# Causal attention in a fused layer: second score pass in four row tiles and four PSUM banks

## The chip, the cores and the metric

The kernel runs on one NeuronCore of a Trainium2 chip. The metric is the device time of one execution in microseconds (us); the table below gives three runs and one profiled execution. About 0.3% of the time, 1.6 us, is what a measurement of this kernel can tell from no change.

## The reference

The input x has two sequences of 1024 tokens with 128 features. It is layer-normalised to xn; the result is x plus a gated linear recurrence on xn plus a transformer block on xn. The recurrence branch and the expert layer are the same in both kernels. The part that is changed is the causal attention with 16 heads of size 4:

```python
xn = _layernorm(x, axis=-1)
x = x + _L0_attn_ref(xn, ...) + _L0_ffn_ref(xn, ...)
# in _L0_ffn_ref, with b, s, H, HD = 2, 1024, 16, 4:
h = _rmsnorm(x, g1)
c = h @ w_down
q = _rope(split(c @ wq), pos)
k = _rope(split(c @ wk), pos)
v = split(c @ wv)
scores = jnp.einsum('bhqd,bhkd->bhqk', q, k) / jnp.sqrt(jnp.float32(HD))
causal = jnp.tril(jnp.ones((s, s), bool))
scores = jnp.where(causal, scores, -jnp.inf)
attn = jax.nn.softmax(scores, axis=-1)
o = jnp.einsum('bhqk,bhkd->bhqd', attn, v).transpose(0, 2, 1, 3).reshape(b, s, L)
x = x + o @ w_up
# then: top-2 of 8 experts on _rmsnorm(x, g2), silu(t w1) * (t w3), w2, gated sum
```

## The kernel before

The 2048 tokens are cut into four chunks n of 512; chunks 0 and 1 are the first sequence, 2 and 3 the second. Heads are taken in groups of four (`GH`). A unit u is one chunk with one group of heads, so there are 16 units, and u = 4n + g. In an odd chunk a query sees the 512 keys of the chunk before and, causally, its own; in an even chunk only its own. Each head has 32 rows of SBUF: q and k are stored as sums of bf16 parts, with slots that carry the maximum of the row.

A unit goes through two passes over the scores.

**First pass, "fill".** Queries are in the partitions. PE writes the scores of one tile of 128 queries against its keys into one of two buffers `s1[0]`, `s1[1]` of two PSUM banks each (1024 columns), the causal mask being added by one more small matmul (L959). DVE takes the negated row maximum out of it with one TENSOR_REDUCE into `negm` (L743). In an odd chunk there are 16 fills a unit, one for each tile t and head j, with 512 + 128(t+1) columns (L954 the chunk before, L957 the own part); in an even chunk 6 fills, with 2 or 4 heads in one buffer. Fills of unit u+1 are issued among the steps of unit u. When a unit's fills are reduced, POOL splits the maximum in four short instructions ("m"), PE transposes the queries with it (L969, "q2T") and ACT copies them to `q2T`.

**Second pass, "step".** Keys are in the partitions: for a tile kt of 128 keys and its w = 512, 384, 256 or 128 queries PE writes transposed scores (L983), ACT takes the exponential into `P` (L607), POOL zeroes the triangle on the diagonal (L515), and PE multiplies by the values into `pv` (L1001), the four heads of a tile kt side by side in 32 output rows each. The four heads' P of one kt are a quad; `P` holds two quads. An odd unit has 8 quads (w = 512 five times, then 384, 256, 128), an even unit four (512, 384, 256, 128). There are two one-bank buffers `s2[0]`, `s2[1]`, and one step fills one of them: one head at w = 512 or 384, two heads at 256, four at 128. So a quad of w = 512 is four steps and four exponentials. Each score matmul uses all 128 rows, since `kpad` holds zeros in the rows of the other heads.

After a unit's last quad DVE copies `pv` to `pvs` (L748), PE transposes it (L1010, "oT"), and DVE divides (L755, L758). Between the units lie a chunk's prologue (normalisation, projections, rope, splits) and the work behind a chunk's attention (projection up, router, gates). The experts follow the last unit; their first step or two (`EARLY`, "moe_h", L1063 to L1065) are put inside it.

The order on every engine comes from one list, `plan()`: each event has a due time worked out from constants (`UNIT_US`, `LEAD`, `PV_LAG`, ...) and the list is sorted by it. Every engine runs its own instructions in this order and waits on semaphores: a fill for `s1_free` of the fill two before, a step for `exp_done` of the step two before, the exponential for `s2_full` and `pv_done`, a pv for `exp_done` and `mask_done`. An engine that waits holds up all that stands behind it.

## Time and profile before

| | us |
|---|---|
| median of 3 runs | 524.76 |
| the three runs | 524.64, 524.76, 525.90 |
| profiled execution, time | 523.57 |
| profiled execution, span of the core | 521.7 |
| PE busy (matmuls) | 451.0 (86%) |
| DVE busy | 334.0 (64%) |
| ACT busy | 259.9 (50%) |
| POOL busy | 220.0 (42%) |

The units follow each other from about 48 us to 349 us of the span; the copy of `q2T` that opens the unit starts at 81.0 for unit 3, 95.6 for unit 4, 118.6 for unit 5, 153.2 for unit 6, 177.8 for unit 7, 203.2 for unit 8, 256.9 for unit 12, 278.7 for unit 13, 304.4 for unit 14 and 325.6 for unit 15. The rest, to 521.7, is the experts and the recurrence. A matmul's row in the trace is its latency: matmuls overlap, so the distance between the starts tells what one costs in a stream. "Idle before" is the idle time of an engine ahead of an instruction, with what ended it.

### The profile page before, as it was taken

To read this page: it belongs to the slowest core of one execution; us is meant where nothing else is said; L and a number is where in the kernel's file an instruction comes from. 1 tells how busy PE (TensorE), PEld (TensorE's weight loads), DVE (VectorE), ACT (ScalarE), POOL (GpSimd) and SP (SyncE) were. 2 spreads that over 40 slices of the span, in tenths; PEclk is the share of its full clock that TensorE was granted. 3 is DMA by queue.
4 is the path that set the end of the run, shared out by engine and by line. 5 is a ranking of instruction groups with operands and counts; after the bars stand their busy time and mean duration, and the time that the engine had idled before them with its cause. 6 is when DMAs were issued, how large, how long until landed. Compare 5 with 4: busy or idle time off the path is not lost.

```text
span 521.7 us, 7531 instructions
## 1 busy us (share of the span) xinstructions
PE 451.0 (86%) x2725; PEld 236.7 (45%) x2758; DVE 334.0 (64%) x569; ACT 259.9 (50%) x458; POOL 220.0 (42%) x292
## 2 busy tenths in 40 slices
PE   3465997998889889987899899889998998998996
PEld 2343543434343334553334343235565665665563
DVE  2857679896958675679997877014683653553463
ACT  2112765675576657753577567763623423423421
POOL 6513353357420422352203122036475485476464
PEclk9978999999999999999999999999999999999999
DMA  3062100000001000100004000031004003000000
GB/s 97 0 200 104 41 3 0 1 1 1 1 1 42 0 3 0 43 2 0 3 1 162 1 1 1 3 119 43 0 1 182 1 0 162 21 1 0 21 0 20
DMA packets 9155, 16.75 MB, mean 32 GB/s; under 512 B 1504, under 2 KB 8352, under 8 KB 8352
## 3 DMA queue, kind: packets, MB, share of 16 engines
q1 hardware_dynamic: 8016, 16.06, 9.1%
q8 instruction: 22, 0.36, 0.3%
q10 hardware_dynamic: 1104, 0.22, 0.2%
q14 instruction: 13, 0.11, 0.1%
HBM read 13.06 MB, written 1.11 MB: 27 GB/s over the span
## 4 chain that ended last, share of the span: by engine, by line
PE 64%; DVE 16%; ACT 10%; issue 4%; POOL 3%; DMA 1%; SPq 0%; ACTq 0%; POOLq 0%; DVEq 0%
PE pv L1001 12%; PE s L983 9%; PE pv L1075 9%; DVE negm L743 8%; ACT P L607 6%; PE s L1063 5%; PE s L1065 5%; PE s L1064 5%; PE s L957 5%; PE s L954 3%; ACT qkT L581 2%; PE s L959 2%; PE misc L1010 1%; PE misc L925 1%; PE misc L1081 1%
## 5 line engine op out<-in xcount | busy, mean ns | idle before, releaser
L607 ACT ACTIVATE P<-s 128x512 f32<-128x512 f32 (+1 forms) x304 | 165.9, 574 | 94.0 <-PE s L983 91.0
L743 DVE TENSOR_REDUCE negm<-s 128x1 f32<-128x640 f32 (+6 forms) x176 | 176.8, 1026 | 50.4 <-PE s L959 48.9
L541 POOL TENSOR_TENSOR gated_sb<-silu_sb,gate_all 128x512 f32<-128x512 f32 x64 | 84.5, 1324 | 60.9 <-ACT silu_sb L632 49.0
L983 PE MATMUL s<-q2T,kpad_words 128*128 128x512 bf16 (+3 forms) x367 | 101.7, 326 | 6.7 <-ACT P L607 4.2
L515 POOL TENSOR_SCALAR_AFFINE_SELECT P<-P 128x512 f32<-128x512 f32 x64 | 41.2, 645 | 145.1 <-ACT P L607 145.1
L1001 PE MATMUL pv<-P,vaug 128*32 128x512 f32 (+3 forms) x768 | 81.8, 498 | 4.5 <-POOL P L515 3.9
L632 ACT ACTIVATE silu_sb<-s 128x512 f32<-128x512 f32 x64 | 38.2, 599 | 92.0 <-PE s L1065 91.5
L957 PE MATMUL s<-kpad_words,qkT 128*128 128x128 bf16 (+3 forms) x254 | 69.7, 308 | 6.9 <-DVE negm L743 5.1
L1063 PE MATMUL s<-t_hi,w_hi 128*128 128x512 f32 x128 | 73.0, 571 | 0.0
L1075 PE MATMUL pv<-hid,w_sb 128*128 128x512 f32 x128 | 66.9, 605 | 7.0 <-ACT pvs L638 4.1
L983 PEld LDWEIGHTS s<-q2T,kpad_words 128*128 128x128 bf16 x384 | 32.5, 98 | 72.5 <-ACT P L607 59.4
L848 DVE TENSOR_TENSOR hid<-gated_sb,s 128x512 f32<-128x512 f32 x64 | 42.8, 681 | 34.6 <-POOL gated_sb L541 34.6
L959 PE MATMUL s<-msk,idh 128*128 128x128 bf16 x256 | 54.1, 225 | 1.1 <-DVE negm L743 1.0
L1065 PE MATMUL s<-t_hi,w_lo 128*128 128x512 f32 x128 | 50.5, 395 | 0.0
L954 PE MATMUL s<-kpad_words,qkT 128*128 128x512 bf16 x114 | 43.6, 382 | 7.8 <-DVE negm L743 6.8
L1064 PE MATMUL s<-t_lo,w_hi 128*128 128x512 f32 x128 | 50.0, 391 | 0.0
L957 PEld LDWEIGHTS s<-kpad_words,qkT 128*128 128x128 bf16 x256 | 25.8, 101 | 23.3 <-issue 8.4
L959 PEld LDWEIGHTS s<-msk,idh 128*128 128x128 bf16 x256 | 25.9, 101 | 18.0 <-issue 0.9
L1075 PEld LDWEIGHTS pv<-hid,w_sb 128*128 128x128 f32 x128 | 22.4, 188 | 21.1 <-DVE hid L848 9.1
L1064 PEld LDWEIGHTS s<-t_lo,w_hi 128*128 128x128 f32 x128 | 24.2, 189 | 15.9 <-issue 12.9
L1063 PEld LDWEIGHTS s<-t_hi,w_hi 128*128 128x128 f32 x128 | 24.1, 188 | 15.8 <-issue 13.0
L748 DVE COPY pvs<-pv 128x512 f32<-128x512 f32 x16 | 11.0, 685 | 24.8 <-PE pv L1001 24.8
(164 smaller groups left out, 462.1 us busy)
## 6 DMA issues: line engine op xcount, KB each, us to landing
gate_all<-gate_rows SPq DMA_DIRECT2D x4, 2048.0 KB, 7.3
kpad_words<-qkT SPq DMA_DIRECT2D x16, 128.0 KB, 2.5
kpad_words<-in_w SPq DMA_DIRECT2D x1, 2048.0 KB, 7.7
xin<-in_x SPq DMA_DIRECT2D x4, 256.0 KB, 4.6
w_sb<-in_w SPq DMA_DIRECT2D x1, 1024.0 KB, 9.6
out<-rec SPq DMA_DIRECT2D x2, 256.0 KB, 2.3
out<-A SPq DMA_DIRECT2D x2, 256.0 KB, 2.4
W_sb<-in_W SPq DMA_DIRECT2D x1, 128.0 KB, 9.4
```

Source lines behind the costliest of these rows:

```text
L541: pool.tensor_tensor(gated_sb[:, e % 2], silu_sb[:, e % 2], gate_all[:, n % 2, k // 2, :], ALU.mult)\
L607: act.activation(P[:, quad % 2, heads[0]:heads[-1] + 1, 0:w], s2[s % 2][:, 0:w * len(heads)].rearrange("p (j q) -> p j q", q=w), ACT.Exp, ...
L743: dve.tensor_reduce(negm[:, u % 2, t, heads[0]:heads[-1] + 1], src, axis=AX.X, op=ALU.max, negate=True).then_inc(s1_free, 1)
L954: pe.matmul(s1[f % 2][:, base:base + CHUNK], q, kpad[KPART[n - 1]][:, GH * g + j, :], start=True, stop=True)
L957: pe.matmul(s1[f % 2][:, base:base + own], q, kpad[KPART[n]][:, GH * g + j, 0:own], start=True, stop=False)
L959: last = pe.matmul(s1[f % 2][:, base + own - 128:base + own], idh[:, :], msk[:, :], start=False, stop=True)
L983: last = pe.matmul(s2[s % 2][:, w * i:w * (i + 1)], part[:, GH * g + j, 128 * (kt % TILES):128 * (kt % TILES + 1)], q2T[:, u % 2, CHUNK - ...
L1001: last = pe.matmul(pv[32 * j:32 * (j + 1), CHUNK - w:CHUNK], vaug[:, TILES * (n - n % 2) + kt, col:col + 32], P[:, quad % 2, j, 0:w], star ...
L1063: pe.matmul(dst, w_hi[:, c], t_hi[:, n, :], start=True, stop=False)
L1064: pe.matmul(dst, w_hi[:, c], t_lo[:, n, :], start=False, stop=False)
L1065: pe.matmul(dst, w_lo[:, c], t_hi[:, n, :], start=False, stop=True).then_inc(full, 1)
L1075: pe.matmul(pv[:, :], w2_sb[:, k, :], hid[:, s % HID_BUFS], start=(k == 0), stop=(k == STEPS_MOE - 1)).then_inc(y_done, 1)
```

## The change

In the second pass a step is now a whole quad. `s2` becomes one buffer of four banks; head j of the group goes to bank j. Its matmul takes only the 32 rows that hold the head, of `kpad` and of `q2T`, so the four matmuls of a step sit in four row tiles of the PE array. One exponential covers the four heads (128 x 4w). There is one such buffer, so the step of a quad waits for the exponential of the quad before it (`exp_done` of `quad`, where it was two steps back).

The banks come from the first pass: `s1[0]` and `s1[1]` have one bank each. In an odd chunk a fill is now either the 512 columns of the chunk before (`piece` 0, one head) or the own part (`piece` 1, with four heads for t = 0, two for t = 1, one for t = 2 and 3): 27 fills where there were 16. An even chunk has 11 where there were 6. Each piece has its own maximum in `negm`, and for odd chunks a new DVE instruction joins the two (`m_joined`) before POOL's four.

The constants of the order are changed: `UNIT_US`, `FILL_COST`, `STEP_COST`, the lag of pv behind its step (`PV_LAG` 0.01, 0.5 for masked quads), and `EARLY` is 1. For the experts `h1` and `h3` use the banks of `s1` and of `s2`, still three pairs.

```diff
-EARLY = 2
+EARLY = 1
...
+    out = [(t, [j], 0) for t in range(TILES) for j in range(GH)] if n % 2 else []
+    for t in range(TILES):
+        per = (4, 2, 1, 1)[t]
+        out += [(t, list(range(j, j + per)), 1) for j in range(0, GH, per)]
+    return sorted(out, key=lambda f: (f[0], f[2], f[1]))
...
-UNIT_US = [10.21, 22.65, 9.69, 21.25]
+UNIT_US = [10.0, 20.5, 9.7, 20.0]
...
-        s1 = [ctx.enter_context(nc.psum_tensor(f"s1_{i}", [128, 1024], fp32)) for i in range(2)]
-        s2 = [ctx.enter_context(nc.psum_tensor(f"s2_{i}", [128, CHUNK], fp32)) for i in range(2)]
+        s1 = [ctx.enter_context(nc.psum_tensor(f"s1_{i}", [128, CHUNK], fp32)) for i in range(2)]
+        s2 = ctx.enter_context(nc.psum_tensor("s2", [128, GH, CHUNK], fp32))
...
-                    act.activation(P[:, quad % 2, heads[0]:heads[-1] + 1, 0:w],
-                                   s2[s % 2][:, 0:w * len(heads)].rearrange("p (j q) -> p j q", q=w),
-                                   ACT.Exp, scale=0.5).then_inc(exp_done, 1)
+                    act.activation(P[:, quad % 2, :, 0:w], s2[:, :, 0:w], ACT.Exp, scale=0.5).then_inc(exp_done, 1)
...
+                elif event == "m" and UNITS[at[0]][0] % 2:
+
+                    u, = at
+                    dve.wait_ge(s1_free, FILLS_TO[u])
+                    dve.tensor_tensor(negm[:, u % 2, 1], negm[:, u % 2, 1], negm[:, u % 2, 0], ALU.min)\
+                        .then_inc(m_joined, 1)
...
-                    if s >= 2:
-                        pe.wait_ge(exp_done, s - 1)
+                    if quad:
+                        pe.wait_ge(exp_done, quad)
                     part = kpad[KPART[n - n % 2 + kt // TILES]]
...
+                    for j in range(GH):
+                        rows = slice(32 * j, 32 * j + 32)
+                        last = pe.matmul(s2[:, j, 0:w],
+                                         part[rows, GH * g + j, 128 * (kt % TILES):128 * (kt % TILES + 1)],
+                                         q2T[rows, u % 2, CHUNK - w:CHUNK], start=True, stop=True)
                     last.then_inc(s2_full, 1)
```

PE, unit 14, one quad of w = 512 before the change: from one pv to the next. `s1_0`, `s1_1` are the first-pass buffers, `s2_0`, `s2_1` those of the second pass.

```order
L1001 MATMUL pv<-P,vaug 32x512 x4
L983 MATMUL s2_0<-q2T,kpad_words 128x512
L954 MATMUL s1_0<-kpad_words,qkT 128x512
L957 MATMUL s1_0<-kpad_words,qkT 128x512
L959 MATMUL s1_0<-msk,idh 128x128
L983 MATMUL s2_1<-q2T,kpad_words 128x512
L983 MATMUL s2_0<-q2T,kpad_words 128x512
L954 MATMUL s1_1<-kpad_words,qkT 128x512
L957 MATMUL s1_1<-kpad_words,qkT 128x512
L959 MATMUL s1_1<-msk,idh 128x128
L983 MATMUL s2_1<-q2T,kpad_words 128x512
L1001 MATMUL pv<-P,vaug 32x512 x4
```

Two fills lie between two pvs, and the score matmuls are spread among them. The same engine and unit after the change, from one step to the next (L992 is now the score matmul, L961 the fill of the chunk before, L1009 the pv):

```order
L992 MATMUL s2<-q2T,kpad_words 128x512 x4
L1009 MATMUL pv<-P,vaug 32x512 x4
L961 MATMUL s1_0<-kpad_words,qkT 128x512
L961 MATMUL s1_1<-kpad_words,qkT 128x512
L961 MATMUL s1_0<-kpad_words,qkT 128x512
L961 MATMUL s1_1<-kpad_words,qkT 128x512
L992 MATMUL s2<-q2T,kpad_words 128x512 x4
```

The step and its pv stand together, and four fills, two for each buffer, follow in a row. In the last part of unit 14, behind the last fill of unit 15, PE now has:

```order
L992 MATMUL s2<-q2T,kpad_words 128x384 x4
L1009 MATMUL pv<-P,vaug 32x512 x4
L992 MATMUL s2<-q2T,kpad_words 128x256 x4
L1009 MATMUL pv<-P,vaug 32x384 x4
L977 MATMUL misc<-idh,qst 128x128 x4
L992 MATMUL s2<-q2T,kpad_words 128x128 x4
```

Steps and pvs alternate with no fills between them, as they do through unit 15.

## Rows read from the trace of the kernel before

**Rows 1.** Stretches: length; busy PE, PEld, DVE, ACT, POOL; granted clock, DMA share, GB/s.

```profile
36.00:177.80 141.80, 121.21 (x916) 55.92 (x930) 114.06 (x179) 83.45 (x151) 55.83 (x95) 0.98 0.08 27
203.20:325.60 122.40, 111.35 (x879) 51.67 (x885) 97.37 (x141) 77.92 (x145) 31.95 (x64) 1.00 0.07 23
36.00:48.10 12.10, 6.88 (x42) 4.04 (x42) 11.07 (x17) 0.03 (x1) 5.09 (x9) 0.80 0.54 222
81.00:95.60 14.60, 12.06 (x91) 5.22 (x92) 12.97 (x15) 7.21 (x13) 5.28 (x11) 1.00 0.00 1
177.80:203.20 25.40, 22.39 (x162) 9.55 (x161) 16.03 (x30) 15.75 (x31) 7.51 (x13) 1.00 0.01 1
256.80:278.70 21.90, 21.46 (x159) 8.40 (x153) 19.01 (x29) 15.68 (x31) 3.50 (x8) 1.00 0.07 18
304.40:325.60 21.20, 20.30 (x146) 7.49 (x140) 16.16 (x27) 15.31 (x30) 3.56 (x8) 1.00 0.00 1
325.60:349.20 23.60, 19.81 (x135) 6.97 (x133) 1.23 (x4) 16.99 (x33) 3.82 (x6) 1.00 0.05 13
```

**Rows 2.** DVE, 36 to 325.6 us: what it waited for, us, times, longest.

```profile
DVE negm L743 <- PE s L959: 48.6, 59, 2.6
```

**Rows 3.** Groups by shape: count, busy us, mean ns of one, idle before it.

```profile
L607 ACT ACTIVATE P<-s 128x512 f32<-128x512 f32 x240 | 136.0, 596 | 74.9 <-PE s L983 72.3 <-remote 0.4
...
L743 DVE TENSOR_REDUCE negm<-s 128x1 f32<-128x1024 f32 x32 | 38.2, 1215 | 3.6 <-PE s L959 3.6
...
L607 ACT ACTIVATE P<-s 128x384 f32<-128x384 f32 x64 | 30.0, 491 | 19.2 <-PE s L983 18.7
...
L743 DVE TENSOR_REDUCE negm<-s 128x1 f32<-128x640 f32 x32 | 25.6, 819 | 12.0 <-PE s L959 12.0
...
L743 DVE TENSOR_REDUCE negm<-s 128x4 f32<-128x512 f32 x8 | 5.5, 690 | 2.8 <-PE s L959 2.1 <-POOL qst L500 0.6
...
L755 DVE RECIPROCAL rden<-misc 128x16 f32<-128x16 f32 x16 | 4.1, 254 | 5.3 <-PE misc L1010 5.0
```

**Rows 4.** Timeline, unit 14, one quad: start, us, engine, instruction, idle before it.

```profile
314.41 1.06 PE L1001 MATMUL pv<-P,vaug 128*32 128x512 f32 x8
...
315.63 0.38 PE L954 MATMUL s<-kpad_words,qkT 128*128 128x512 bf16 x1
...
315.83 2.38 ACT L607 ACTIVATE P<-s 128x512 f32<-128x512 f32 x4 [0.72 <-PE s L983]
315.85 0.38 PE L957 MATMUL s<-kpad_words,qkT 128*128 128x512 bf16 x1
...
316.06 0.22 PE L959 MATMUL s<-msk,idh 128*128 128x128 bf16 x1
...
317.20 0.38 PE L983 MATMUL s<-q2T,kpad_words 128*128 128x512 bf16 x1
...
317.51 1.07 PE L1001 MATMUL pv<-P,vaug 128*32 128x512 f32 x8
318.50 0.10 PEld L983 LDWEIGHTS s<-q2T,kpad_words 128*128 128x128 bf16 x1 [0.84 <-ACT P L607]
...
319.16 0.22 PE L959 MATMUL s<-msk,idh 128*128 128x128 bf16 x1
...
319.42 1.23 DVE L743 TENSOR_REDUCE negm<-s 128x1 f32<-128x1024 f32 x1 [0.41 <-PE s L959]
```

**Rows 5.** Timeline, unit 15 and the first expert steps.

```profile
327.53 3.33 ACT L607 ACTIVATE P<-s 128x512 f32<-128x512 f32 x6 [0.78 <-PE s L983]
...
338.21 0.58 PE L1063 MATMUL s<-t_hi,w_hi 128*128 128x512 f32 x1
...
339.54 0.40 PE L1065 MATMUL s<-t_hi,w_lo 128*128 128x512 f32 x1
...
347.22 0.60 ACT L607 ACTIVATE P<-s 128x512 f32<-128x512 f32 x1 [0.37 <-PE s L983]
...
349.89 0.66 PE L1010 MATMUL misc<-idf,pvs 128*128 128x128 f32 x4 [0.81 <-DVE pvs L748]
```

More of the change, by code:

```diff
@@ L121, in plan @@
         closed = start[u] - LEAD[n]
-        spread = shares([FILL_COST + len(heads) * (CHUNK * (n % 2) + 128 * (t + 1)) for t, heads, _ in fills])
+        spread = shares([FILL_COST + width(f) for f in fills])
         for k, f in enumerate(fills):
@@ L126, in plan @@
         add(start[u] - Q2T_AHEAD, "q2T", u)
-        spread = shares([STEP_COST + w * len(heads) for _, heads, w in steps])
-        for k, (kt, heads, w) in enumerate(steps):
+        spread = shares([STEP_COST + w * GH for _, w in steps])
+        for kt, w in steps:
             us = UNIT_US[n]
-            add(start[u] + us * spread[k], "step", u, k, kt, heads, w)
-            if heads[0] == 0 and (kt or u):
-                lag = [j for j, s in enumerate(steps) if s[0] == kt][-1]
-                after = start[u] + us * (spread[lag] + PV_LAG / len(steps))
+            add(start[u] + us * spread[kt], "step", u, kt, w)
+            if kt or u:
+                lag = PV_LAG_MASKED if kt > TILES * (n % 2) or not kt else PV_LAG
+                after = start[u] + us * (spread[kt] + lag / len(steps))
                 add(after, "pv", u if kt else u - 1,
@@ L991, in _ @@
                     quad, r = before(QUADS_TO, u) + kt, kt - TILES * (n % 2)
[L992 to L993 removed]
+                    pe.wait_ge(exp_done, quad + 1)
                     if r >= 0:
```

111 lines of the change are left out of this document (51 added, 60 removed).

## The prediction, made before the result was known

> **What bounds the kernel now.** I read the busy time by stretch first, then the waits of DVE, then the timeline of one unit, and compare units, because the whole-span shares mix the attention with the experts (from 349 us on the work is the same but for its first step). In the attention two engines are close to full: in unit 14 PE's matmuls cover 20.3 of 21.2 us and DVE 16.2; in unit 12 it is 21.5 and 19.0 of 21.9; in unit 3 DVE is busy 12.97 of 14.6 us, 89% [rows 1]. Over 36 to 325.6 us without unit 7, DVE is busy 114.1 + 97.4 = 211.4 of 264.2 us, 80%, and its main wait is for fills, 48.6 us [rows 1, 2]. ACT has room: 15.3 of 21.2 in unit 14. Unit 15 has no fills and lasts as long as the others (23.6), so there the loop of steps, exponentials and pv alone sets the time.
>
> The timeline of unit 14 shows that loop. From one pv to the next it is 317.51 - 314.41 = 3.10 us; in it ACT runs four exponentials in 2.38 and idles 0.72 behind pv, and DVE makes two reductions of 1.2 and idles up to 0.4 [rows 4]. PE spends 0.99 on the pv (317.51 to the next weight load at 318.50) and 0.31 from the last score matmul to the pv, where two matmuls of one kind are 0.22 apart (315.63, 315.85) [rows 4]: changing the form of the tiles costs 0.09. The other way the 0.99 holds it.
>
> **What the change removes.** ACT: an exponential costs 596 ns at 512 columns and 491 at 384 [rows 3], so 0.82 ns a column and 0.18 us fixed; 128x2048 takes 1.86 against 4 x 0.596 = 2.38, a gain of 0.53, and the same at w = 384, 0.18 at 256, none at 128. That is 3.4 us an odd unit and 1.2 an even one, 37 in all, but on an engine that mostly waits. PE: if four row tiles run side by side, a w = 512 step costs 0.22 instead of 0.88 in the stream. The trace has no row tiles. The nearest row is the pv, four column tiles: eight records fit into 1.07 us though the scores' single 512-column matmul takes 0.38 [rows 4], so tiles do overlap. I take one matmul (0.39) for a step, and for the other end no overlap, 3 x 0.22 more; starts 0.05 apart by weight loads would add 0.16. The Trainium skill, TensorE: Matmul & The Clock Gate, section "Measured speedup vs the span model", gives 3.07x for four row tiles at 512 columns. By it a step takes 4 x 0.38 / 3.07 = 0.50, an estimate, or 0.11 more on each of 48 quads of w = 512, 5 us; no row here shows it.
>
> **What it adds.** DVE: a reduction is 819 ns at 640 columns and 1215 at 1024, so 1.03 ns a column and 0.16 us fixed; the 512-column row, 690 ns, fits [rows 3]. The columns stay the same, the instructions grow from 16 to 27 an odd unit: 11 x 0.16 = 1.76, and the join, priced between 0.18 and the 254 ns of a 128x16 reciprocal, at 0.25 [rows 3]. That makes 2.0 us for each of eight odd sets of fills and 5 x 0.16 = 0.8 for each of eight even ones, 22 us on the engine with the least room. POOL's "m" waits for the join, but PE comes to the transposes only one step and one or two pvs after the last fill (3.5 us against 0.3 + 1.5), so this I cost at nothing; without that cover it would be 0.3 us a unit.
>
> **The cover of the fills**, which decides. Take the w = 512 quad of the new order: step, pv, four fills. Let DVE end a reduction at T and so free a bank. PE issues the last of the four fills at T + 0.05 (the way PE to DVE is 0.04: the mask matmul ends at 319.38, DVE starts at 319.42 [rows 4]; I take the same the other way). The step starts 0.31 later, the pv 0.34 after it, the next fill 0.99 after that, and it is in PSUM 0.43 later: T + 2.12. DVE had two 0.69 us reductions from T on, 1.38, and idles 0.74. So the quad takes 4 x 0.69 + 0.74 = 3.50 us, against 3.10 now. Before, each bank pair held 1.2 us of work and only one score matmul and the pv came between fills; now the banks hold half, and PE in its fixed order passes them a block of 1.3 us. ACT, at 1.86 + 0.5 a quad, is not the limit. The Trainium skill, TensorEngine Tiling (Array Packing), section "PSUM Bottleneck", warns that tiling speeds up TensorE and leaves the evacuation of PSUM as it was, and that this can become the limit; the two reductions per bank pair above are such a case, made worse by smaller banks.
>
> **Sum, unit by unit.** Unit 12 after: 27 reductions 18.0, pv copy 0.68, two short divisions 0.48 and the join 0.25 make 19.4 of DVE; idle is 0.74 in two quads of four full fills, 0.8 in a third, 1.1 where the transposes lie between the fills, which replaces one of them, and 1.5 in the four narrow or mixed quads, 4.1 together: 23.5 against 21.9, +1.6. Unit 14, whose last part has no fills: 21.8 against 21.2, +0.6. Units 4, 5, 6 and 13 carry prologue or router work on DVE that can lie in the new idle time; between 0 and 2.0 I take +1.0 each, +4.0. Units 3 and 11, even steps with odd fills and DVE at 89%: the 2.0 in full, +4.0. The six other even units gain a shorter chain and pay 0.8 of DVE: -0.3 each, -1.8. Unit 7, few fills (DVE 16.0 of 25.4): 5 x 0.6, less for places where the prologue's projections hold PE, -2.5. Unit 15: now 20.3 us from the first exponential to the end of the last (327.53 to 347.82 [rows 5]); after, five quads of 1.86 + 0.54, then 1.98, 1.56 and 0.6, and about 1.1 where an expert step holds PE, 17.2: -3.1. One expert step is no longer inside unit 15: 339.54 - 338.21 = 1.33 and a last matmul, 1.4 us; 0.8 of PE's idle time ahead of 349.89 can hold part [rows 5], so +0.9. Total 1.6 + 0.6 + 4.0 + 4.0 - 1.8 - 2.5 - 3.1 + 0.9 = **+3.7 us**. A cross-check: DVE without unit 7 becomes 211.4 + 8 x 2.0 + 7 x 0.8 = 233.0 us; 264.2 + 8.4 = 272.6 makes that 85% busy, between unit 14 now (76%) and unit 12 (87%).
>
> The profiled run is 523.57, the median 524.76, 1.2 higher; 524.76 + 3.7 = 528.5.
>
> **Rivals.** (1) *Faster: DVE becomes truly full.* If the reaction times are shorter or the idle 0.74 falls where other DVE work lies, DVE could be 90% busy, as in unit 3 now: 233.0 / 0.90 = 258.9, -5.3, with -2.5, -3.1 and +0.9: -10.0, 514.8; at 92% it is 509. For it: PE gives up 0.66 us a wide quad and is now the busiest engine. Against: the order puts step and pv in one block. Chance 0.28. (2) *Slower: the row tiles start apart or drain.* With 0.16 to 0.3 us more in a step on 96 quads, in the block that DVE waits for, 10 to 15 us on top: 538 to 544. It decides once a step takes over 0.5 us. Chance 0.15. (3) *No overlap of row tiles:* 0.66 more a wide quad, 4.2 an odd unit and 1.6 an even one, three quarters on the path: +35, 563. Against it stands the pv's overlap. Chance 0.05. (4) *A wash*, 524.8: the gains on ACT and PE and the price on DVE hide in each other's idle time. Chance 0.10. (5) *The clock.* The granted clock is 1.00 in the rows of the units, but 0.80 in 36 to 48 us, where PE is busy 6.9 of 12.1 us [rows 1]; PE in the new order waits about 0.9 of 3.5 us. If the lower level came for 20 us, with 15 us of PE work in them, that would double: up to +15, 543. Chance 0.02. **My forecast**, the coupled loop at 523 to 534, has 0.40.
>
> **Numbers.** Range 512 to 541: it leaves out half of rival 1's fast tail, part of rival 2 and rival 3. Faster by over 0.3% (1.6 us, what a measurement can tell): 0.28 and 0.04 of the forecast's own spread, 0.32. Same: 0.10 + 0.03 = 0.13. Slower: 0.55.
>
> **What would show it.** Right: in units 12 and 14 idle time of DVE of 0.6 to 0.9 us before the first reduction behind each wide pv, ended by the fill L961; the fills' reductions at 0.69; exponentials 128x2048 at 1.86; four score matmuls within 0.45 us; unit 15 shorter by 3 us; ACT idle most of 1 us a quad. Wrong: unit 12 at 21 us or less with DVE over 90% busy (rival 1); a step from first to last matmul of over 0.5 us (rivals 2, 3); a clock below 1.00.

## The result and the profile after

The changed kernel takes 550.1 us (median of 4 runs, 548.4 to 553.1) against 524.7 of the kernel before, a ratio of 1.0485 [1.0434, 1.0536]: 25.4 us slower. The forecast was 528.5 with a range of 512 to 541, so the sign, to which it gave 0.55, was right and the size was far off. The profiled run took 548.41 us; its span is 546.7 where it was 521.7, 25.0 more.

First the page of the changed kernel: busy time by engine, the granted clock in 40 slices of 13.7 us, and the chain that ended last, by engine and by line.

```profile
PE 436.6 (80%) x2730; PEld 213.6 (39%) x2758; DVE 342.8 (63%) x705; ACT 235.8 (43%) x250; POOL 219.5 (40%) x292
...
PEclk9778999999979898869999989979999999999999
...
PE 53%; DVE 25%; ACT 9%; issue 6%; POOL 4%; DMA 1%; another core or an unknown queue 1%; SPq 0%; ACTq 0%; POOLq 0%; DVEq 0%
DVE negm L745 15%; PE pv L1083 9%; PE pv L1009 9%; ACT P L613 5%; PE s L1071 5%; PE s L1073 5%; PE s L1072 5%; PE s L965 5%; PE s L992 3%; PE s L961 3%; PE s L967 2%; ACT qkT L587 2%; PE misc L933 1%; PE misc L944 1%; PE misc L1089 1%
```

Two things to see. The reductions (`negm`, L745) make 15% of the chain where they made 8%, and DVE as a whole 25 where it was 16. And the clock is below its full level in slices after the first six, where the kernel before had none. That is a resource of which the rows of before showed nothing past 50 us.

Next the groups by shape, with count, busy us, mean ns of one, and the idle time before them with its releasers.

```profile
L745 DVE TENSOR_REDUCE negm<-s 128x1 f32<-128x512 f32 x192 | 125.0, 685 | 34.2 <-PE s L961 15.0 <-PE s L967 13.9 <-remote 4.7
L613 ACT ACTIVATE P<-s 128x2048 f32<-128x2048 f32 x48 | 90.1, 1877 | 48.5 <-PE s L992 48.3
...
L965 PE MATMUL s<-kpad_words,qkT 128*128 128x512 bf16 x55 | 23.3, 437 | 17.0 <-DVE negm L745 16.4
...
L992 PE MATMUL s<-q2T,kpad_words 32*128 32x512 bf16 x192 | 19.4, 393 | 5.1 <-ACT P L613 3.9 <-DVE negm L745 0.8
```

The prices of single operations came out as forecast: a reduction of 512 columns 685 ns, the exponential of 128x2048 1877 ns (1.86 forecast). What is new is the time that PE waits for reductions before fills: 38.8 us over all forms of L965 and L961 (16.4 of it in the row above), where it was 11.9 in the kernel before. PE waits for DVE and DVE waits for PE: 50.4 us of idle time before its reductions became 61.8.

The timeline of unit 14, two quads and what stands around them (start, us, engine, instruction, idle before it):

```profile
332.48 1.89 DVE L745 TENSOR_REDUCE negm<-s 128x1 f32<-128x512 f32 x3 [0.36 <-PE s L961]
...
334.15 0.39 PE L992 MATMUL s<-q2T,kpad_words 32*128 32x512 bf16 x4
...
334.48 1.06 PE L1009 MATMUL pv<-P,vaug 128*32 128x512 f32 x8
334.60 1.88 ACT L613 ACTIVATE P<-s 128x2048 f32<-128x2048 f32 x1 [1.54 <-PE s L992]
335.47 0.34 PE L965 MATMUL s<-kpad_words,qkT 128*128 128x384 bf16 x1
...
335.90 0.56 DVE L745 TENSOR_REDUCE negm<-s 128x1 f32<-128x384 f32 x1 [0.83 <-PE s L967]
...
337.73 0.40 PE L992 MATMUL s<-q2T,kpad_words 32*128 32x512 bf16 x4
...
338.06 1.06 PE L1009 MATMUL pv<-P,vaug 128*32 128x512 f32 x8
...
339.28 0.38 PE L961 MATMUL s<-kpad_words,qkT 128*128 128x512 bf16 x1 [0.16 <-issue]
339.48 1.29 DVE L745 TENSOR_REDUCE negm<-s 128x1 f32<-128x512 f32 x2 [0.87 <-remote]
340.23 0.39 PE L961 MATMUL s<-kpad_words,qkT 128*128 128x512 bf16 x1 [0.57 <-DVE negm L745]
...
341.15 0.40 PE L992 MATMUL s<-q2T,kpad_words 32*128 32x512 bf16 x4
```

This is the coupled loop of the forecast, at full clock: DVE idles 0.83 and 0.87 us behind the block of step and pv (0.74 forecast), and the quad with four fills of 512 columns, the one that was forecast, takes 341.15 - 337.73 = 3.42 us (3.50 forecast; 3.10 in [rows 4]). The one before it, whose fills have 384 columns, takes 3.58. The four row tiles stand beside each other: four matmuls in 0.39 to 0.40 us, where one takes 0.38 [rows 4]. The row on L992 says the same of all 192 of them: the mean is that of one matmul.

Then the stretches of units 9, 12, 14 and 15 (length; busy PE, PEld, DVE, ACT, POOL; granted clock, DMA share, GB/s), to be held against [rows 1]:

```profile
224.82:244.62 19.80, 15.80 (x129) 8.78 (x130) 8.82 (x16) 9.89 (x11) 6.72 (x12) 0.74 0.13 27
275.73:298.76 23.03, 18.91 (x151) 5.96 (x152) 19.09 (x40) 12.60 (x11) 3.42 (x8) 1.00 0.01 1
326.69:349.71 23.02, 17.22 (x142) 5.28 (x140) 17.40 (x36) 12.94 (x9) 3.36 (x8) 1.00 0.00 1
349.71:373.60 23.89, 17.35 (x128) 5.19 (x125) 1.68 (x7) 15.14 (x13) 3.25 (x6) 0.79 0.05 12
```

Units 12 and 14 are 1.1 and 1.8 us longer at a clock of 1.00. Unit 9 takes 19.8 us where it took 10.7, at a mean clock of 0.74, and unit 15, for which a gain of 3 us was forecast, has gained nothing at 0.79. Where the clock falls, the same instruction costs more. This is PE and DVE just ahead of unit 9:

```profile
211.44 0.72 DVE L718 CAST qst<-A 128x512 bf16<-128x512 f32 x1
...
212.02 0.43 PE L1009 MATMUL pv<-P,vaug 128*32 128x128 f32 x8
212.07 0.81 DVE L719 CAST qst<-A 128x256 bf16<-128x256 f32 x1
...
214.22 0.83 DVE L725 TENSOR_TENSOR qst<-A,qst 128x256 bf16<-128x256 f32 x1
...
214.97 1.14 DVE L745 TENSOR_REDUCE negm<-s 128x1 f32<-128x384 f32 x2
215.57 0.61 PE L965 MATMUL s<-kpad_words,qkT 128*128 128x512 bf16 x1 [3.12 <-DVE negm L745]
...
219.41 1.83 PE L1009 MATMUL pv<-P,vaug 128*32 128x512 f32 x8
```

DVE has the prologue of the next chunk in its queue (L715 to L725) in front of two reductions; both one-bank buffers are full, and PE stands still for 3.12 us. What it runs afterwards is at the lower of the two levels, 1.2 in place of 2.4 GHz: the fill takes 0.61 us and not 0.39, the pv 1.83 and not 1.06. Summed over slices of 10 us from 50 us on, (1 - granted clock) x time is 22.1 us in the changed kernel and 0.9 in the kernel before. I call this the lost clock below. The last slices reach past the end of the span, which puts 0.7 to 1.1 us into each of these sums; within the span they are 21.1 and 0.0.

Unit 9 itself, the largest single loss, shows no wait for a reduction. PE has 135 matmuls in it where the kernel before had 101, so part of its 9.1 us is work that now falls into it. It waits for ACT's small copies, one of them behind a long exponential, and from 232 to 240 us its clock is 0.50:

```profile
227.43 1.88 ACT L613 ACTIVATE P<-s 128x2048 f32<-128x2048 f32 x1 [0.15 <-PE s L992]
...
229.21 0.58 ACT L587 ACTIVATE oT<-misc 64x512 f32<-64x512 f32 x1
...
229.93 0.38 PE L944 MATMUL misc<-idh,qst 128*128 128x128 bf16 x4 [1.73 <-ACT oT L587]
...
233.86 2.07 PE L1032 MATMUL misc<-wup_sb,oT 64*128 64x128 f32 x8 [1.11 <-ACT qkT L587]
```

From the first unit's transposes to the last exponential PE waits 35.0 us for reductions in the changed kernel and 7.9 in the kernel before; for ACT's small copies 9.7 and 5.2; and for POOL's splitting of the maximum, ahead of the transposes, 5.4 and 0. Most of the new waiting is for reductions, but not all of it.

The intervals from one unit's transposes (`q2T` on PE) to the next, in us; the last four columns are experiments told below:

| unit | before | after | first pass alone, 2 banks | 4 banks | after + idle matmuls | after, plan and lag |
|---|---|---|---|---|---|---|
| 0, 1, 2 | 32.9 | 32.9 | 34.4 | 33.1 | 32.9 | 33.2 |
| 3 | 14.6 | 16.4 | 15.6 | 15.5 | 16.4 | 16.5 |
| 4, 5, 6 | 81.7 | 88.5 | 86.3 | 81.1 | 87.1 | 87.4 |
| 7 | 25.7 | 23.3 | 24.7 | 24.4 | 23.1 | 27.4 |
| 8 | 12.8 | 14.6 | 12.8 | 12.9 | 13.1 | 12.4 |
| 9 | 10.7 | 19.8 | 11.6 | 11.6 | 17.3 | 12.3 |
| 10, 11 | 30.2 | 31.1 | 31.5 | 28.3 | 33.6 | 35.3 |
| 12 | 21.8 | 23.2 | 24.1 | 21.7 | 23.2 | 22.2 |
| 13 | 25.7 | 27.9 | 26.4 | 25.2 | 26.5 | 25.8 |
| 14 | 20.9 | 23.0 | 22.6 | 20.9 | 23.0 | 20.7 |
| 15, to its last exponential | 23.2 | 23.0 | 23.2 | 23.2 | 20.6 | 19.8 |
| lost clock | 0.9 | 22.1 | 2.2 | 2.0 | 5.0 | 16.8 |

### The profile page after: what moved, and what is told of

It reads as the page before. It is cut to its first block, busy times and chain, and to the rows that moved or that the text cites. A ratio compares the mean times of both kernels' runs of the same rounds, so it can differ in the third digit from the quotient of the medians.

```text
span 546.7 us, 7472 instructions
## 1 busy us (share of the span) xinstructions
PE 436.6 (80%) x2730; PEld 213.6 (39%) x2758; DVE 342.8 (63%) x705; ACT 235.8 (43%) x250; POOL 219.5 (40%) x292
## 4 chain that ended last, share of the span: by engine, by line
PE 53%; DVE 25%; ACT 9%; issue 6%; POOL 4%; DMA 1%; another core or an unknown queue 1%; SPq 0%; ACTq 0%; POOLq 0%; DVEq 0%
DVE negm L745 15%; PE pv L1083 9%; PE pv L1009 9%; ACT P L613 5%; PE s L1071 5%; PE s L1073 5%; PE s L1072 5%; PE s L965 5%; PE s L992 3%; PE s L961 3%; PE s L967 2%; ACT qkT L587 2%; PE misc L933 1%; PE misc L944 1%; PE misc L1089 1%
## 5 line engine op out<-in xcount | busy, mean ns | idle before, releaser
L745 DVE TENSOR_REDUCE negm<-s 128x1 f32<-128x512 f32 (+3 forms) x304 | 189.8, 657 | 61.8 <-PE s L967 40.9
L613 ACT ACTIVATE P<-s 128x2048 f32<-128x2048 f32 (+1 forms) x96 | 139.2, 1450 | 128.3 <-PE s L992 128.2
L1009 PE MATMUL pv<-P,vaug 128*32 128x512 f32 (+3 forms) x768 | 88.3, 533 | 3.0 <-POOL P L521 2.8
L965 PE MATMUL s<-kpad_words,qkT 128*128 128x128 bf16 (+3 forms) x247 | 69.3, 324 | 26.5 <-DVE negm L745 24.8
L965 PEld LDWEIGHTS s<-kpad_words,qkT 128*128 128x128 bf16 x256 | 25.8, 102 | 81.9 <-DVE negm L745 68.6
L967 PE MATMUL s<-msk,idh 128*128 128x128 bf16 x256 | 52.7, 233 | 1.2 <-issue 0.5
L961 PE MATMUL s<-kpad_words,qkT 128*128 128x512 bf16 x109 | 40.4, 392 | 15.4 <-DVE negm L745 14.0
L1072 PE MATMUL s<-t_lo,w_hi 128*128 128x512 f32 x128 | 50.4, 394 | 0.0
L992 PE MATMUL s<-q2T,kpad_words 32*128 32x512 bf16 (+3 forms) x384 | 34.1, 345 | 7.2 <-ACT P L613 5.5
L1071 PEld LDWEIGHTS s<-t_hi,w_hi 128*128 128x128 f32 x128 | 24.3, 190 | 17.7 <-issue 14.8
L961 PEld LDWEIGHTS s<-kpad_words,qkT 128*128 128x128 bf16 x128 | 11.4, 97 | 49.8 <-DVE negm L745 44.6
L1072 PEld LDWEIGHTS s<-t_lo,w_hi 128*128 128x128 f32 x128 | 24.5, 191 | 15.9 <-issue 12.9
L1083 PEld LDWEIGHTS pv<-hid,w_sb 128*128 128x128 f32 x128 | 22.4, 188 | 21.1 <-DVE hid L856 9.1
L967 PEld LDWEIGHTS s<-msk,idh 128*128 128x128 bf16 x256 | 26.5, 103 | 1.6 <-issue 1.2
L1073 PEld LDWEIGHTS s<-t_hi,w_lo 128*128 128x128 f32 x128 | 24.3, 190 | 5.7
```

Of the source, the lines that this page charges most:

```text
L613: act.activation(P[:, quad % 2, :, 0:w], s2[:, :, 0:w], ACT.Exp, scale=0.5).then_inc(exp_done, 1)
L745: dve.tensor_reduce(negm[:, u % 2, piece, t, heads[0]:heads[-1] + 1], src, axis=AX.X, op=ALU.max, negate=True).then_inc(s1_free, 1)
L961: last = pe.matmul(s1[f % 2][:, :], q, kpad[KPART[n - 1]][:, GH * g + j, :], start=True, stop=True)
L965: pe.matmul(s1[f % 2][:, base:base + own], q, kpad[KPART[n]][:, GH * g + j, 0:own], start=True, stop=False)
L967: last = pe.matmul(s1[f % 2][:, base + own - 128:base + own], idh[:, :], msk[:, :], start=False, stop=True)
L992: last = pe.matmul(s2[:, j, 0:w], part[rows, GH * g + j, 128 * (kt % TILES):128 * (kt % TILES + 1)], q2T[rows, u % 2, CHUNK - w:CHUNK], st ...
```

## The experiments

At the start there were three theories for the 25 us. **Coupling**: the loop of the forecast, PE's block in front of two small buffers. **Clock**: PE's longer waits bring the lower level, which lengthens what follows. **Long exponential**: one instruction of 1.88 us holds the score banks and ACT's small copies. Ratios are to the kernel before, run on the same chip.

### 1. The first pass alone

The kernel before, with only the first pass of the change, in the first halves of its two buffers:

```diff
-    if n % 2 == 0:
-        return [(0, [0, 1, 2, 3], 128), (1, [0, 1, 2, 3], 256), (2, [0, 1], 512), (2, [2, 3], 512),
...
+    out = [(t, [j], 0) for t in range(TILES) for j in range(GH)] if n % 2 else []
...
-FILL_COST = 373.9
+FILL_COST = 150.0
...
+                    dve.tensor_tensor(negm[:, u % 2, 1], negm[:, u % 2, 1], negm[:, u % 2, 0], ALU.min)\
+                        .then_inc(m_joined, 1)
```

> Edit: the kernel before, with only the first pass of the change: fills of at most 512 columns in the first half of each of its two buffers (the second half stays unused), a reduction and a maximum for each chunk, the join of the maxima, 28 and 11 fills a unit in place of 16 and 6. The second pass stays that of the kernel before: two-bank ring of steps, exponentials of 512 columns, pv behind two fills. DVE theory (more and shorter reductions, one bank less ahead): DVE's work grows by 0.16 us for each added reduction, about 12 us for all odd units and 5 for the even ones, of which the forecast put about half on the path: 530 to 540 us, i.e. a third to a half of the 25 us. Second-pass theory (the block of step and pv, and the long exponentials that hold ACT's small copies): the first pass alone costs little, 523 to 529 us. Clock theory: if PE waits more for DVE, the granted clock falls below 0.99 after 50 us and the time goes above 540 us.

537.9 us, 1.0270 [1.0227, 1.0313]: 13.4 us, half of the loss, and with hardly any clock lost after 50 us (2.2). This half is not the clock and not the second pass. It is spread over the table: 0.7 to 2.3 us in each unit that runs beside the fills of an odd one (3 to 6 and 11 to 14), 0 to 1.2 in units 0 to 2 and 8 to 10, while unit 7 gained 1.0.

### 2. How many banks the first pass has

The same kernel, with the four halves of its two buffers as a ring of four one-bank buffers, and then of three:

```diff
+        ring = [s1[i % 2][:, CHUNK * (i // 2):CHUNK * (i // 2 + 1)] for i in range(4)]
...
-                    if f >= 2:
-                        pe.wait_ge(s1_free, f - 1)
+                    if f >= 4:
+                        pe.wait_ge(s1_free, f - 3)
```

> Edit: the kernel before with the first pass of the change (fills of at most 512 columns, a maximum for each chunk, the join), but in a ring of four one-bank buffers, the halves of its two, in place of two. With two it took 537.9 us, 13.4 more than before. Depth theory (PE and DVE hand over one bank at a time, so DVE waits out PE's blocks): most of the 13.4 us goes, 525 to 530 us. Work theory (220 more reductions' fixed parts and the joins, some 9 to 19 us of DVE work): 534 to 538 us, DVE's idle time before reductions unchanged.

> Edit: the kernel before with the changed first pass in a ring of three one-bank buffers (two gave 537.9 us, four gave 520.6). Depth theory: DVE reduces a bank in 0.69 us and PE's longest block between two fills (step or pv and what stands beside it) is 1.1 to 1.5 us, so two banks ahead cover nearly all of it: 521 to 526 us, most of the gain by the third bank. If depth counted in equal parts: 528 to 531 us.

Two banks 537.9, three 526.6 (1.0035 [1.0011, 1.0059]), four 520.6 us (0.9911 [0.9896, 0.9926]). The added reductions and the join are the same in all three, so their work is not what costs: with four banks the changed first pass is 4.5 us **faster** than the old one. The third bank brings 11.3 us and the fourth 6.0; the result for three lies between my two ranges, nearer to the first, and the one for four is below both, 4.4 us under the range of the depth theory. (The expectation counts 220 more reductions; there are 128 more, 304 in place of 176.) What moves is the wait of PE for a reduction. The waits of PE before fills from 60 to 325 us (engine, tile, line; for whom; us, times, longest): first the kernel with two banks, then with three, then with four.

```profile
PE s L973 <- DVE negm L753: 9.2, 24, 1.3
PE s L969 <- DVE negm L753: 6.5, 17, 0.8
```

```profile
PE s L974 <- DVE negm L754: 5.1, 11, 1.3
PE s L970 <- DVE negm L754: 2.2, 4, 0.7
```

```profile
PE s L974 <- DVE negm L754: 2.7, 8, 0.8
PE s L970 <- DVE negm L754: 1.1, 3, 0.7
```

15.7, 7.3 and 3.8 us: 8.4 less for the third bank and 3.5 for the fourth, three quarters and over half of the 11.3 and 6.0 us of time. In the kernel before it is 7.9, in the changed kernel 29.0.

### 3. The block of step and pv

The changed kernel with the pv planned half a quad behind its step, so that fills lie between:

```diff
-PV_LAG = 0.01
+PV_LAG = 0.5
```

> Edit: the changed kernel, with a value product (pv) planned half a quad after the score step instead of right behind it, so that one to three fills of the first pass lie between step and pv; no work is added or taken away. Coupling theory: PE's block in front of a bank shrinks from 1.45 us to two blocks of 0.4 and 1.07 us, DVE's idle time for each wide quad falls from 0.74 to about 0.4 us, units 12 and 14 shorten from 23.0 us each by 1 to 2.5 us and the kernel goes to 530 to 540 us. If the long exponential or the prologue's work on DVE sets the quad, the order inside it is worth nothing: 547 to 552 us. Clock theory: units 12 and 14 (full clock already) change by less than 1 us; a gain comes, if at all, out of the stretches at the lower clock.

544.7 us, 1.040 [1.036, 1.044]: 5.4 less, above the range that I gave the coupling theory. Unit 14 did what that theory says, 21.3 in place of 23.0; unit 12 gained only 0.7 (22.5). Over the table, units 12 to 14 gain 4.5 us, unit 15, where the order has no fills, 3.7, and units 10 and 11 lose 5.4. The clock lost stays 22, but it has moved: unit 15 now runs at 1.00, and from its first long exponential to the end of the last it takes 17.1 us where the changed kernel takes 20.9. From its timeline of unit 14, one block is now two:

```profile
333.83 1.07 PE L1009 MATMUL pv<-P,vaug 128*32 128x512 f32 x8
334.83 0.60 PE L961 MATMUL s<-kpad_words,qkT 128*128 128x512 bf16 x2
335.26 0.69 DVE L745 TENSOR_REDUCE negm<-s 128x1 f32<-128x512 f32 x1 [0.55 <-PE s L961]
335.37 0.40 PE L992 MATMUL s<-q2T,kpad_words 32*128 32x512 bf16 x4
```

DVE idles 0.55 behind the pv, not 0.85.

### 4. The planned unit times

```diff
-UNIT_US = [10.0, 20.5, 9.7, 20.0]
+UNIT_US = [10.21, 22.65, 9.69, 21.25]
```

> Edit: the changed kernel with the four planned unit times of the kernel before (10.21, 22.65, 9.69, 21.25 in place of 10.0, 20.5, 9.7, 20.0 us). The prologue, posted work and weight splits have absolute places in the plan, so shorter units let the third chunk's split fall 9 us later relative to the units, in front of the fills of unit 9, where PE waited 3.1 us for DVE. Plan theory: that wait goes, unit 9 falls from 19.8 to 11 to 15 us, the kernel to 540 to 546 us. If the collision only moves to another unit: 547 to 553 us, with the long unit elsewhere. Coupling and clock theory in the pure form (place of the prologue of no matter): 548 to 552 us and the same 22 us of lost clock.

> Edit: the changed kernel with both the planned unit times of the kernel before and the value product half a quad behind its step. The second alone gave 544.7 us (5.4 less than the changed kernel). If the two are independent: 544.7 less what the plan alone gives, 535 to 541 us. If both gain from the same waits (the granted clock): no better than the better of the two, 541 to 546 us.

The plan alone gives 549.9 us, no difference from 550.1 that can be told, with runs from 546.6 to 555.4: unit 9 falls to 12.3, but unit 7 rises by 5.9 and unit 10 by 4.7. The collision has moved, as the second reading said. The time fits the third reading too, but not its lost clock of 22 us: it is 15.5 within the span. Unit 15, at a clock of 1.00, again takes 17.1 us. These are units 7 and 10 of that kernel, in the columns of the stretches above:

```profile
190.10:219.40 29.30, 22.00 (x162) 8.26 (x162) 16.74 (x38) 13.21 (x10) 7.83 (x13) 0.89 0.00 1
244.10:264.40 20.30, 17.28 (x109) 7.18 (x106) 14.27 (x28) 6.24 (x7) 5.13 (x10) 0.66 0.01 1
```

Together with the lag it gives 537.7 us, 1.0247 [1.0215, 1.0278]: 12.4 less, where the two singly gave 0.2 (with that scatter) and 5.4. They are hardly independent, and I can't say which collision the pair avoids that neither avoids alone. What it does say: reordered like this, the changed second pass costs as much as the old one with the same first pass (537.9). Two constants of the order undo as much as the second half of the loss; what the row tiles and the long exponential save on their engines does not show in the time of either kernel. It is not a clean equality: unit 15 is 3.4 us shorter than with the old second pass, units 10 and 11 are 3.8 longer, and the clock lost is still 16.8.

### 5. The clock

Idle matmuls, whose results nobody reads, laid into the places where PE waits for over 1 us, and four before each of five steps of unit 15:

```diff
+            WARM = {("fill", 6, 22): 3, ("fill", 6, 23): 5, ("fill", 9, 8): 13, ("fill", 11, 10): 5, ("fill", 14, 25): 5,
...
+                for _ in range(idle):
+                    pe.matmul(bank_i, idh[:, :], kpad[KPART[seen_n]][:, 0, :], start=True, stop=True)
```

> Edit: the changed kernel, with idle matmuls (128x512, results never read) put into the program at the twelve places where PE waited over 1 us between 140 and 320 us, 3 to 13 each, about as long as the wait was, and four of them before each of five steps of the last unit, where PE waited 1 us a quad; nothing else moves. They add some 90 matmuls, about 20 us of PE work, all laid into waits. Clock theory: the stretches at the lower clock behind those waits (148 to 156, 186 to 190, 214 to 221, 231 to 241, 319 to 323, 354 to 371 us) go to full clock, the clock lost after 50 us falls from 22 to under 8 us, unit 9 takes 11 to 14 us in place of 19.8, the last unit's second pass 17.5 to 19 in place of 20.9, the whole 535 to 543 us. If the lower clock is only seen where PE has nothing to do anyway and costs nothing: 549 to 556 us with the clock back at 0.98 or more. If PE is not released earlier and idle matmuls outlast their waits: above 553 us.

544.0 us, 1.0373 [1.0341, 1.0405], 1.0 above the range of the clock theory: 93 matmuls of added work make the kernel 6.1 us faster, with the clock lost at 5.0 in place of 22.1. Nothing else was moved, so the clock has a price. Unit 15 shows it cleanest, since no fills and no reductions are in it. The exponentials of its last three quads in the changed kernel, and then with the idle matmuls:

```profile
364.57 1.45 ACT L613 ACTIVATE P<-s 128x1536 f32<-128x1536 f32 x1 [0.46 <-PE s L992]
370.14 1.02 ACT L613 ACTIVATE P<-s 128x1024 f32<-128x1024 f32 x1 [4.12 <-PE s L992]
371.65 0.60 ACT L613 ACTIVATE P<-s 128x512 f32<-128x512 f32 x1 [0.48 <-PE s L992]
```

```profile
360.12 1.45 ACT L613 ACTIVATE P<-s 128x1536 f32<-128x1536 f32 x1 [0.45 <-PE s L1011]
363.44 1.02 ACT L613 ACTIVATE P<-s 128x1024 f32<-128x1024 f32 x1 [1.87 <-PE s L1011]
364.81 0.60 ACT L613 ACTIVATE P<-s 128x512 f32<-128x512 f32 x1 [0.34 <-PE s L1011]
```

Between the first two lies a pv and the expert step: ACT waits 4.12 us for them at the lower level and 1.87 at the full one. From the first exponential to the end of the last, unit 15 takes 20.9 us in the one and 18.5 in the other (20.3 in the kernel before). But the clock is not half of the loss: unit 9 fell from 19.8 to 17.3 only, above the 11 to 14 that the clock theory gave it, and 17 us of clock given back were worth 6. That 6 is net of the idle matmuls, which have a price of their own: unit 15 takes 18.5 us with them, but 17.1 in the kernels of experiments 3 and 4 (plan alone), where its clock is 1.00 without any.

> Edit: the changed kernel with the planned unit times of the kernel before and the value product half a quad behind its step (537.7 us, 16.8 us of clock lost after 50 us), and idle matmuls (128x512, never read) laid into its own longest waits of PE, twelve places with 4 to 10 each and four before each of five steps of the last unit. If order and clock are separate prices: the clock lost falls under 7 us and the time by 4 to 7 us, to 531 to 534 us, below the 537.9 us of the changed first pass with the old second pass. If the order's 12 us were the clock's price under another name: 536 to 540 us with the clock at 0.975 or more. Idle matmuls that outlast their waits: above 540 us.

The same on the reordered kernel of experiment 4 gives 536.7 us, 1.0214 [1.0156, 1.0271]: 10 us of clock given back (16.8 to 6.7) are worth 1.0 us there, inside the scatter of the runs (533.9 to 538.3). The time lies in the range of the second reading, by which the order's 12 us and the clock's 6 are largely the same microseconds, those of a waiting PE. Its other condition, a clock of 0.975 or more, was not met (0.967), and the 1.0 is a net sum here too: unit 3 takes 2.2 us more than without the idle matmuls, unit 5 2.3 and unit 9 1.9, units 7 and 10 2.9 and 3.6 less. So the overlap of the two prices is likely but not shown. What the changed kernel's rows show is that the lower clock comes behind waits, and lengthens PE's work after them.

Another way to keep PE busy doesn't pay. Each fill of the earlier chunk twice:

```diff
+                            pe.matmul(s1[f % 2][:, :], q, kpad[KPART[n - 1]][:, GH * g + j, :],
+                                      start=True, stop=True)
```

> Edit: the changed kernel, with each cross fill's matmul (512 columns, the earlier chunk's keys) issued twice into the same bank, the second overwriting the first; 128 matmuls more, all else alike. The mean granted clock of the changed kernel was 0.946, and most of its loss stands behind stretches in which PE waits. Clock theory (half of the 24 us is TensorE at its lower level): PE is kept busier where it waits for the reductions, the mean granted clock rises to 0.97 or more, unit 9 (244.6 to 260.2 us less the start of the unit before) shortens by 5 us or more, and the time goes to 536 to 548 us although work was added. Coupling theory (DVE waiting behind PE's block alone makes the 24 us): the clock matters little, each duplicate lies on the path where it is the first fill behind a block, 0.2 to 0.4 us for some 50 quads, and the time goes to 555 to 575 us.

561.0 us, 1.0703 [1.0678, 1.0728], in the range of the coupling theory: work on the path, 10.9 us for 128 matmuls. The clock lost fell by 5 us, and it bought nothing that could be seen.

### 6. Row tiles against full rows

```diff
-                                         part[rows, GH * g + j, 128 * (kt % TILES):128 * (kt % TILES + 1)],
-                                         q2T[rows, u % 2, CHUNK - w:CHUNK], start=True, stop=True)
+                                         part[:, GH * g + j, 128 * (kt % TILES):128 * (kt % TILES + 1)],
+                                         q2T[:, u % 2, CHUNK - w:CHUNK], start=True, stop=True)
```

> Edit: the changed kernel, with the four score matmuls of a step over all 128 rows again (the other heads' rows are zeros in the keys), so that they run one after the other and not as four row tiles beside each other; everything else stays. In the profile of the changed kernel four row tiles take 0.39 to 0.40 us together; four full ones need about 4 x 0.22 us and latency more, 1.0 to 1.2 us. If the row tiles bring what they seem to (0.6 to 0.8 us of PE for each of 96 quads, of which 56 are on the path behind PE's block): plus 35 to 60 us, 585 to 610 us. If PE's waits absorb it, since it waits about 100 us in all for DVE and ACT: plus 5 to 20 us. Clock theory adds that the granted clock rises above 0.946, because PE is busy for longer, which gives back up to 12 us.

574.3 us, 1.0963 [1.0924, 1.1002]: 24.2 us more than with row tiles, between my two ranges. A step in its last unit:

```profile
380.76 1.04 PE L992 MATMUL s<-q2T,kpad_words 128*128 128x512 bf16 x4 [0.97 <-ACT P L613]
```

1.04 us in place of 0.40. In the order of the change the row tiles are worth 24 us net of the clock, which is better with full rows (7.4 us lost within the span, and 21.1 with row tiles). The likely reason is that the step stands in the block for which DVE waits. They are not the fault of the result; they only shorten a block that the kernel before, with its score matmuls strewn between fills, did not have.

### 7. The long exponential and the split of the banks

The changed kernel with each quad handed over as two pairs of heads, two exponentials of 128x1024, the order of PE's matmuls unchanged; and the same with the plan and the lag of experiment 4:

```diff
-                    act.activation(P[:, quad % 2, :, 0:w], s2[:, :, 0:w], ACT.Exp, scale=0.5).then_inc(exp_done, 1)
+                    pair = slice(2 * p, 2 * p + 2)
+                    act.activation(P[:, quad % 2, pair, 0:w], s2[:, pair, 0:w], ACT.Exp, scale=0.5).then_inc(exp_done, 1)
```

> Edit: the changed kernel with its quad of scores handed over as two pairs of heads, each with its own exponential of 128x1024 (1.03 us in the rows) and its own release of two banks, in place of one of 128x2048 (1.88 us); the order of PE's matmuls is the same to the last. ACT works 0.18 us more per quad. Long-exponential theory: ACT's small copies wait at most 1 us less each, and PE's next scores need only the first pair's exponential, so the 1.0 us that PE waits per quad of the last unit falls to about 0.1 to 0.4; the last unit's second pass 17.5 to 19.5 us in place of 20.9, unit 9 shorter by 2 to 4 us, the whole 540 to 546 us. If PE's waits in the other units are for DVE and not for ACT (5 us of waits of the score step in all of the trace): 547 to 552 us; ACT's added 17 us of work then stays hidden.

> Edit: the kernel with pairs, and in addition the planned unit times of the kernel before and the value product half a quad behind its step (the last two together, without pairs, gave 537.7 us). If what is left of the second pass's price is the long exponential: 530 to 535 us, below the 537.9 us of the changed first pass with the old second pass. If nothing of the second pass's price is left at 537.7 and the rest is all ring depth: 536 to 540 us.

549.3 us (1.0475 [1.0438, 1.0511]) and 538.3 (1.0244 [1.018, 1.0307]), against 550.1 and 537.7 without pairs: no difference in either. Unit 15 does gain (16.4 us from its first long exponential to the last, at a clock of 1.00), and units 0 to 2, 4 to 6, 10 and 11 give back 7.2 us. So the late release of the four score banks is not the second half of the loss. ACT's small copies are another matter, which this edit doesn't test: both exponentials of a quad still run one behind the other ahead of a copy. The copy of unit 9 again came behind 1.94 us of exponentials, PE waited 1.77 us for it (1.73 before), and unit 9 is 19.8 us in both. What speaks against the copies as the main cause is their size: PE waits 9.7 us for them in the changed kernel and 9.0 in the reordered one that is 12.4 us faster.

Last, the change with its banks split the other way: four for the first pass, two for a single buffer of one pair of heads, row-tiled, with the planned times and the two early expert steps of the kernel before, and a pv lag of 0.38:

```diff
-        s1 = [ctx.enter_context(nc.psum_tensor(f"s1_{i}", [128, CHUNK], fp32)) for i in range(2)]
-        s2 = ctx.enter_context(nc.psum_tensor("s2", [128, GH, CHUNK], fp32))
+        s1 = [ctx.enter_context(nc.psum_tensor(f"s1_{i}", [128, CHUNK], fp32)) for i in range(4)]
+        s2 = ctx.enter_context(nc.psum_tensor("s2", [128, 2, CHUNK], fp32))
```

> Edit: the change with its banks split otherwise: a ring of four one-bank buffers in the first pass, and row-tiled score steps of two heads into the two remaining banks under one exponential of 128x1024, used in turn with PE (no second buffer), with the planned times of the kernel before. If DVE sets the time as in the four-buffer ring of the kernel before (520.6 us): the same, 518 to 523 us, whatever the row tiles save on PE. If the single pair buffer (0.35 us of PE, 1.03 of ACT, two handovers of 0.2 to 0.5 us, twice a quad, 2.6 to 3.2 us) sets the quad: 522 to 535 us. If what PE saves by row tiling (0.6 us a quad) also counts: 510 to 517 us.

547.4 us, 1.0442 [1.0395, 1.0488], above all three ranges. Its score steps (count, busy us, mean ns; idle before them) wait for the exponential that frees their only buffer:

```profile
L995 PE MATMUL s<-q2T,kpad_words 32*128 32x512 bf16 (+3 forms) x384 | 66.4, 343 | 32.0 <-ACT P L616 30.0 <-DVE negm L748 0.3
```

In the changed kernel PE idled 7.2 us before this line. The handover that was taken from DVE's side has come back on ACT's, by the size of these waits. Nobody's time per quad (0.4 of PE, 1.03 of ACT, twice) explains 547 by itself; the waits, 30 us, do about as much as the 27 us by which it lies above the four-bank kernel of experiment 2.

## Why the prediction was right and wrong

By its terms, each against the intervals of the table (span 521.7 to 546.7; the first unit starts 0.9 us later):

| term | forecast | measured |
|---|---|---|
| unit 12 | +1.6 | +1.4 |
| unit 14 | +0.6 | +2.1 |
| units 4, 5, 6, 13 | +4.0 | +9.0 |
| units 3 and 11 | +4.0 | +2.8 |
| six other even units | -1.8 | +10.9 (unit 9 +9.1, unit 8 +1.8) |
| unit 7 | -2.5 | -2.4 |
| unit 15, to its last exponential | -3.1 | -0.2 |
| the rest to the end | +0.9 | +0.6 |

**Right.** The prices of single instructions; the overlap of the row tiles, and with it the fall of rivals 2 and 3. The Trainium skill, TensorE: Matmul & The Clock Gate, section "Measured speedup vs the span model", gives 3.07x for four row tiles of 512 columns; here four took 0.39 to 0.40 us against the 4 x 0.38 of single records, 3.8x, so the measurement decides and the 0.11 us a step was not paid. Against the same step over full rows, 1.04 us in experiment 6, it is 2.6x: the factor depends on what it is divided by. Right too was the mechanism of the coupled loop, in place and size: 0.83 and 0.87 us of idle DVE and a quad of 3.42 us. Units 12, 7 and the two with odd fills came near. Rival 1 (a full DVE) fell: units 12 and 14 have DVE busy 83% and 76%.

**Wrong, first: the cover of the fills was costed on the wide quads alone.** The step "six other even units gain a shorter chain and pay 0.8 of DVE: -0.3 each" took no price for one bank less ahead. Experiment 1 puts it at 0 to 1.2 us for each of them with nothing of the second pass changed, and experiment 2 shows that it is the depth and not the work: 17.2 us between two and four banks. The forecast saw that "the banks hold half", but it reasoned in one quad of the timeline; places where DVE has prologue, router or copy work in front of a reduction need more cover than a regular quad, and units 4, 5, 6 and 13, where such work was thought to "lie in the new idle time" at +1.0 each, cost +9.0 and not +4.0. It added to the waits; it didn't fill them. For these ten units the forecast had +2.2 us and +19.9 was measured, which is 17.7 of the 21.3 us by which the span was missed; the first pass alone makes 8.3 of the 19.9. A term put at nothing came out as something too: PE waits 5.4 us ahead of the transposes for POOL's splitting of the maximum, against 0.2 in the kernel of experiment 1, which has the same join, so it is the new order of the second pass and not the join.

**Wrong, second: the clock.** Rival 5 had it, with "up to +15, 543" and a chance of 0.02. Its own row, a clock of 0.80 where PE was busy 6.9 of 12.1 us [rows 1], should have led it to ask where PE would stand still for long, and for whom. Part of the answer was in the order: seven prologue instructions on DVE ahead of a reduction, with both buffers full, and in unit 9 small copies on ACT. Measured: 22 us of clock lost, and 6 us of time that idle matmuls gave back, their own price taken off. The Trainium skill names the pattern, which I had not weighed: TensorE: Matmul & The Clock Gate, section "A second HAM failure mode: psum-queue depth-cycling", says that a PE which idles a little between groups, as it cycles through its PSUM banks, can fall back to the low clock again and again. The traces agree in part. The clock did fall in a loop that hands over single banks (0.50 in 216 to 220 us), but behind a wait of 3.12 us; with the short waits of experiment 1 (41 before fills, the longest 1.3 us) the clock stayed at 1.00 from 50 to 530 us.

**Wrong, third: unit 15.** Its -3.1 is the loop at full clock, 17.2 us where [rows 5] give 20.3. There the loop did run as worked out: 2.38 us a quad, 2.40 forecast. In the kernels with the lag alone and the plan alone, where the clock of this unit is 1.00, it took 17.1 us from its first long exponential to the end of the last; with idle matmuls 18.5, and in the reordered kernel with idle matmuls 17.7. In the changed kernel, at a clock of 0.79, it took 20.9: the lower level hit the expert step and the pvs, and the gain was gone. So the step that failed here is the clock again, at 3.8 us, and not the loop.

**A term that was too high.** The 22 us of work added to DVE came out as 14.3: 13.0 for the reductions (176.8 to 189.8 us), 0.10 us for each of 128 more and not 0.16, and 0.17 and not 0.25 for each of the eight joins. Reductions behind each other overlap a little (three in 1.89 us, one in 0.69). It made no difference, since DVE's work was not what cost; this error and the first are opposite in sign.

**What stays open.** Experiments 1 and 4 give the account: 13 us (two banks) and 12 us (order of the second pass, of which the lower clock is probably a part; experiment 5 could not set the two prices apart). Which of the collisions between prologue, posted work and fills makes up the 12 wasn't told apart: plan and lag together undo them, singly they don't. Whether ACT's small copies would cost less with shorter exponentials was not tried. The second pass of the change with four banks for the first can't be built, because it wants ten banks.

**A version that beats both**: the kernel before with fills of one bank, a maximum for each chunk and a ring of four one-bank buffers, 520.6 us, 0.9911 [0.9896, 0.9926]. It is the smaller half of the change, in the banks that the larger half had taken. The Trainium skill, TensorEngine Tiling (Array Packing), section "Restrictions and Gotchas", says that row tiling raises the pressure on PSUM, since different row tiles write to different banks. That speaks against the change as it was made, and in this kernel the banks that the row tiles took cost 13.4 of the 25.4 us (experiment 1).

## What to carry to other kernels

Count what a change does to the depth of every handover before counting what it saves: two banks of cover were worth 17 us here. Price a shallower buffer not in the regular loop alone but wherever the consumer has other work queued in front of it; that is where the waits grow long. And look for PE's longest new waits, since the work behind them may run at half the clock, which lengthens them once more.

## What the runs showed of the hardware that was not expected

- Matmuls whose results nobody reads made a kernel faster by 6.1 us (550.1 to 544.0), by filling PE's waits; in the reordered kernel the same was worth 1.0, inside the scatter.
- The second pass of the last unit, with all but the same instructions, took 20.9 us at a granted clock of 0.79 and 17.1 at 1.00.
- Behind a wait of 3.12 us the fill of 512 columns took 0.61 us and not 0.39, the pv of a whole quad 1.83 and not 1.06, and the clock stayed at 0.50 through 216 to 220 us though PE was busy 3.52 of those 4.00 us.
- Four one-bank buffers in place of two two-bank ones: as much PSUM, 128 more reductions, and 4.5 us less time.
- Three reductions in a row took 1.89 us (630 ns each, in unit 14 of the changed kernel), where one alone takes 685.
